# Code groups 2 to 4 stepped over 2048 columns, a new instruction order on ScalarE and VectorE, and a reworked tail

**Profile.** How to read it: one execution, slowest core, us unless ns; L and a number is a source line. 1 busy time by engine, 2 the same in 40 slices (tenths; PEclk the granted TensorE clock), 3 DMA queues, 4 the chain that set the end, 5 groups by cost and what they waited for, 6 DMA issues and landing times.

```text
span 141.7 us, 1929 instructions; the slowest of 8 cores (139.7 to 141.7 us)
## 1 busy us (share of the span) xinstructions
PE 121.7 (86%) x788; PEld 106.6 (75%) x788; DVE 90.5 (64%) x146; ACT 83.4 (59%) x101; POOL 14.4 (10%) x16
## 2 busy tenths in 40 slices
PE   0295899819999998649999999999999999998882
PEld 0240899819999998649999999999999544476761
DVE  0609898999899979999679590429943100038152
ACT  3819999999998999996999759000003100031210
POOL 0003000084000000000000000399000000000000
PEclk9999999885888888876888888888888888888887
DMA  3999999999999999999999998100000000000002
GB/s 110 261 254 331 330 323 333 341 291 355 337 316 362 325 321 353 285 341 335 310 268 342 319 251 312 47 0 0 5 0 0 0 0 0 5 0 0 0 0 74
DMA packets 7688, 27.77 MB, mean 196 GB/s; under 512 B 608, under 2 KB 1528, under 8 KB 7168
## 3 DMA queue, kind: packets, MB, share of 16 engines
q1 hardware_dynamic: 7296, 25.76, 56.7%
q0 software_dynamic: 384, 1.89, 4.0%
HBM read 27.39 MB, written 0.26 MB: 195 GB/s over the span
## 4 chain that ended last, share of the span: by engine, by line
PE 59%; ACT 22%; DVE 10%; DMA 6%; SPq 1%; issue 1%; DVEq 0%
ACT ring L348 20%; PE ps L657 17%; PE ps L615 13%; PE ps L630 11%; PE ps L717 9%; DVE ring L444 6%; DMA ring<-in_nf_q 6%; PE ps L710 2%; PE ps L759 2%; PE ps L744 2%; PE ps L674 2%; DVE ring L463 2%; PE ps L752 1%; ACT q_t L425 1%; PE ps L661 1%
## 5 line engine op out<-in xcount | busy, mean ns | idle before, releaser
L348 ACT ACTIVATE ring<-ring 128x1024 int32<-128x1024 int32 (+5 forms) x80 | 75.1, 1009 | 7.8 <-DMA ring<-in_nf_q 3.1
L444 DVE TENSOR_SCALAR ring<-ring 128x1024 int32<-128x1024 int32 (+5 forms) x74 | 45.8, 665 | 7.8 <-DMA ring<-in_nf_q 4.1
L615 PE MATMUL ps<-yt,ring 128*128 128x128 f32 x224 | 33.3, 325 | 6.8 <-DVE ring L463 3.5
L615 PEld LDWEIGHTS ps<-yt,ring 128*128 128x128 f32 x224 | 32.7, 239 | 7.4 <-DVE ring L463 3.9
L657 PE MATMUL ps<-x1t,w1g 128*128 128x128 f32 x88 | 19.6, 310 | 0.0
L657 PE MATMUL ps<-x1t,w1u 128*128 128x128 f32 x88 | 19.4, 308 | 0.0
L657 PEld LDWEIGHTS ps<-x1t,w1g 128*128 128x128 f32 x88 | 15.7, 223 | 0.2
L657 PEld LDWEIGHTS ps<-x1t,w1u 128*128 128x128 f32 x88 | 15.7, 223 | 0.0
L630 PE MATMUL ps<-ht,ring 128*128 128x128 f32 x112 | 15.5, 308 | 0.0
L630 PEld LDWEIGHTS ps<-ht,ring 128*128 128x128 f32 x112 | 15.2, 223 | 0.0
L717 PE MATMUL ps<-w1d,act_t 128*128 128x512 f32 (+1 forms) x22 | 12.4, 715 | 0.0
(11 more groups left out here) (60 smaller groups left out, 85.1 us busy)
## 6 DMA issues: line engine op xcount, KB each, us to landing
ring<-in_nf_q SPq DMA_DIRECT2D x10, 1024.0 KB, 19.8
w1g<-in_w_g SPq DMA_DIRECT2D x4, 704.0 KB, 24.1
w1u<-in_w_u SPq DMA_DIRECT2D x4, 704.0 KB, 24.2
w1d<-in_w_d SPq DMA_DIRECT2D x2, 1280.0 KB, 25.6
scale_dn<-in_sc_dn SPq DMA_DIRECT2D x1, 1792.0 KB, 23.8
consts<-in_rows SPq DMA_DIRECT2D x1, 1152.0 KB, 16.7
wqg<-in_wq_gu SPq DMA_DIRECT2D x1, 1024.0 KB, 16.6
scale_gu<-in_sc_gu SPq DMA_DIRECT2D x1, 896.0 KB, 21.7
```

The source lines that it names most:

```text
L348: act_.activation(code(g, h, written), code(g, h, read), ACT.Copy, scale=a, bias=b).then_inc(step_done[p], 1)
L444: dve.tensor_scalar(code(g, h, written), code(g, h, read), a, b, ALU.mult, ALU.add).then_inc(step_done[p], 1)
L615: mm = pe.matmul(ps[:, GU_BANKS[j], (slot + g) * P:(slot + g + 1) * P], w[:, (2 * k + g) * P:(2 * k + g + 1) * P], yt[:, k, :], start=(k = ...
```

**Starting point.**

| what | value |
|---|---|
| time, median of 3 runs | 143.59 us (143.28 to 144.03) |
| the profiled execution's own time | 143.53 us |
| its span on the slowest core | 141.7 us |
| TensorE busy | 121.7 us (86%) |
| VectorE busy | 90.5 us (64%) |
| ScalarE busy | 83.4 us (59%) |
| granted TensorE clock of the cores | 0.829 to 0.842 |
| chain that ended last, by engine | PE 59%, ACT 22%, DVE 10%, DMA 6% |
| last gate and up product of layer 1 ends | 68.00 us |
| down LoRA's rank 16 products on the chain (L710) | 1.15 + 1.15 + 0.89 us |
| last down product of layer 2 ends | 125.57 us |
| final add ends | 139.55 us |

**Computes.**

```python
# per row x[b]: (128, 512), all float32 unless said
w = L0_cond_weight[itok_B_3_7[b]]                        # (512, 512), gathered by id
y = x @ w.T
Wg, Wu, Wd = NF4_CODE[q] * absmax[block of 64]           # q int32 in 0..15; (1792, 512) twice and (512, 1792)
x1 = x + (silu(y @ Wg.T) * (y @ Wu.T)) @ Wd.T
# second layer: float FFN of width 1376 with rank 16 LoRA (adapter by itok_B_2_6[b], scale 0.5) on gate, up and down
a  = silu(lora(x1, W_gate)) * lora(x1, W_up)             # (128, 1376)
x2 = bfloat16(lora(a, W_down))
# third: int8-style FFN of width 256
qg, sg = quant(x2 * inv_gate); qu, su = quant(x2 * inv_up)     # scale = max|.|/127 of a row, round
i  = bfloat16(clip(silu(qg @ w_gate.T * sg * s_wgate) * (qu @ w_up.T * su * s_wup), -10, 10))
qi, si = quant(i * inv_inter)
out = x1 + qi @ w_down.T * si * s_wdown
```

**Patch.** Groups 2, 3 and 4 are stepped as one piece of 2048 columns; the other groups stay in two halves. `weights` still goes by the half, so groups 2 to 4 have each their 7 steps once and their scale twice. The loops that set the order of steps on ScalarE and VectorE become two written lists, in which the share of each engine and the places of the y copy, the SiLUs and the products with them are new. Group 1 comes in two loads with a semaphore each, its first ahead of the scale rows; x comes after group 3 and in a contiguous layout; the gather of the conditioning matrix waits for group 1's second load. The 32 filler products ahead of y are gone. The down LoRA's rank 16 products go to four column groups of TensorE (PSUM rows 0, 32, 64, 96) and VectorE adds the four. In the tail x2 is copied and scaled in halves, the gate's rounding goes to ScalarE, the turned tiles are copied in halves by both engines, and the two products interleave; VectorE splits the layer 3 weights after the products of the SiLUs and no longer ahead of them. The second k tile of layer 2 comes one down unit later.

```diff
+WHOLE = range(2, 5)
+PIECES = tuple((g, h) for g in range(GROUPS) for h in ((None,) if g in WHOLE else (0, 1)))
 
 QUADS = -(-FT // 4)
-WAIT_FOR_COND, WAIT_FOR_Q, WAIT_FOR_QI = 32, 10, 9
+TD_PARTS, TD_ROWS = 4, 32
+WAIT_FOR_Q, WAIT_FOR_QI = 8, 9
...
-        QT_BANK, QG_BANK, QI_BANK, OUT_BANKS = 0, 2, 4, (5, 7)
+        QT_BANKS, QG_BANK, QI_BANKS, OUT_BANKS = ((1, 4), (0, 5)), 2, (4, 1), (5, 7)
...
+        def code(p, dt):
+            g, h = PIECES[p]
+            view = ring if dt is F32 else ring.bitcast(I32)
+            return view[:, place(g, 0, GROUP) if h is None else place(g, h * half(g), (h + 1) * half(g))]
+
+        def half_code(i, dt):
+            g, h = divmod(i, 2)
             view = ring if dt is F32 else ring.bitcast(I32)
             return view[:, place(g, h * half(g), (h + 1) * half(g))]
+
+        def piece_of_half(i):
+            g, h = divmod(i, 2)
+            return PIECES.index((g, None if g in WHOLE else h))
...
-            sp.dma_start(ring.bitcast(I32)[:, 0:HEAD + half(0)], first).then_inc(first_in[0], 16)
-            sp.dma_start(code(0, 1, I32), nf_q[0][:, half(0):2 * half(0)]).then_inc(first_in[1], 16)
+            sp.dma_start(ring.bitcast(I32)[:, 0:HEAD + half(0)], first).then_inc(half_in[0], 16)
+            sp.dma_start(code(1, I32), nf_q[0][:, half(0):2 * half(0)]).then_inc(half_in[1], 16)
+            sp.dma_start(code(2, I32), nf_q[1]).then_inc(half_in[2], 16)
             sp.dma_start(spread_f[:], spread).then_inc(spread_in, 16)
-            sp.dma_start(scale_rows[:], sc_rows).then_inc(scale_rows_in, 16)
-            load_q(1)
+            sp.dma_start(scale_rows[:].rearrange("r (u n) -> r u n", u=SPREAD_UNITS), sc_rows.rearrange("u r n -> r u n")
+                         ).then_inc(scale_rows_in, 16)
+            sp.dma_start(code(3, I32), nf_q[2]).then_inc(half_in[3], 16)
             load_q(2)
-            sp.dma_start(xt[:], x_t.rearrange("k p s -> p k s")).then_inc(x_in, 16)
             load_q(3)
+            sp.dma_start(xt[:].rearrange("p k s -> p (k s)"), x_t).then_inc(x_in, 16)
             load_q(4)
             load_scales(0)
             load_q(5)
...
-            pool.wait_ge(q_in[1], 16)
+            pool.wait_ge(half_in[3], 16)
             gather(cond_f[:], cond_w, 0, cond_in)
...
+            def copy_y():
+                act_.wait_ge(pe_y, 1)
+                act_.activation(yt[:].rearrange("p k s -> p (k s)"), ps[:, Y_BANK, :], ACT.Copy, scale=CODE_UNIT
+                                ).then_inc(y_done, 1)
+
             act_.preload_act_table(ACT.Silu)
-            for g in range(SLOTS):
-                for i in range(FRONT):
-                    if (g, i) == Y_AT:
-                        act_.wait_ge(pe_y, 1)
-                        act_.activation(yt[:].rearrange("p k s -> p (k s)"), ps[:, Y_BANK, :], ACT.Copy, scale=CODE_UNIT
-                                        ).then_inc(y_done, 1)
-                    if (g, i) in SILU_AT:
-                        silu_h(SILU_AT[g, i])
-                    if g == 1 and i < BACK:
-                        step(1, FRONT + i)
-                    step(2 * g, i)
-                    if g >= 2 and i < BACK:
-                        step(2 * g - 1, FRONT + i)
-
+            step(0, 0)
+            step(0, 1)
+            step(0, 2)
+            step(1, 1)
+            step(1, 2)
+            step(1, 3)
+            step(1, 4)
+            step(2, 1)
+            step(2, 2)
+            step(3, 0)
+            step(3, 1)
+            step(3, 2)
+            step(4, 0)
+            step(4, 1)
+            step(4, 6)
+            step(5, 5)
+            step(6, 1)
+            copy_y()
+            step(7, 0)
+            step(8, 0)
+            step(6, 3)
+            silu_h(0)
...
-            act_.wait_ge(pe_td, 1)
+            act_.wait_ge(pe_td, TD_PARTS)
             act_.activation(act_t[FLAST:FLAST + RANK, FT - 1, :], ps[0:RANK, TD_BANK, 0:S], ACT.Copy, scale=0.5
-                            ).then_inc(td_done, 1)
+                            ).then_inc(td_part, 1)
 
             act_.wait_ge(pe_x2, 1)
-            act_.activation(x2b[:], ps[:, DOWN_BANK, :], ACT.Copy).then_inc(x2_done, 1)
+            for h in range(2):
+                n = slice(h * HALF, (h + 1) * HALF)
+                act_.activation(x2b[:, n], ps[:, DOWN_BANK, n], ACT.Copy).then_inc(x2_done, 1)
             act_.wait_ge(pe_x1, 1)
             act_.activation(x1_tok[:], ps[:, X1_BANK, :], ACT.Copy).then_inc(x1_tok_done, 1)
-            for g in range(2):
-                act_.wait_ge(pe_qt, g + 1)
-                act_.activation(q_t[:, g].rearrange("p k s -> p (k s)"), ps[:, QT_BANK + g, :], ACT.Copy,
-                                bias=-ROUND).then_inc(qt_done, 1)
+            act_.wait_ge(q_steps, 5)
+            act_.activation(xsm[:, 0, :], xsm[:, 0, :], ACT.Copy, scale=quant[:, 0, 2:3], bias=ROUND).then_inc(gate_ready, 1)
+
+            def turned(g, h):
+                act_.wait_ge(pe_qt, 2 * g + h + 1)
+                act_.activation(q_t[:, g, 2 * h:2 * h + 2, :].rearrange("p k s -> p (k s)"),
+                                ps[:, QT_BANKS[g][h], 0:HALF], ACT.Copy, bias=-ROUND).then_inc(qt_done, 1)
+
+            turned(0, 0)
+            turned(0, 1)
+            turned(1, 1)
             act_.wait_ge(pe_g, 1)
             act_.activation(gu_f[:, 0, :], ps[:, QG_BANK, 0:I1], ACT.Silu, scale=quant[:, 0, 1:2]).then_inc(g_silu, 1)
             act_.wait_ge(pe_qi, 1)
-            act_.activation(qi_t[:].rearrange("p k s -> p (k s)"), ps[:, QI_BANK, 0:IK * S], ACT.Copy,
-                            bias=-ROUND).then_inc(qi_done, 1)
+            act_.activation(qi_t[:, 0, :], ps[:, QI_BANKS[0], 0:S], ACT.Copy, bias=-ROUND).then_inc(qi_done, 1)
...
+                dve.wait_ge(step_done[piece_of_half(i)], len(CHAIN))
...
+            step(5, 4)
+            step(6, 0)
+            weights(4)
+            weights(5)
+            step(5, 6)
+            step(6, 2)
+            weights(6)
+            weights(7)
+            step(7, 1)
+            step(8, 1)
...
+            step(12, 2)
+            step(11, 4)
+            step(10, 6)
+            step(11, 5)
+            step(13, 2)
+            weights(13)
+            h_mul(5)
+            step(13, 3)
+            weights(14)
+            step(12, 6)
+            step(13, 5)
...
-            for k in range(HK):
-                parts(k, wqg, wqg_p, k)
-            for k in range(IK):
-                parts(HK + k, wqd, wqd_p, k)
-
             for i in range(QUADS):
                 a = act_t[:, quad(i)[0]:quad(i)[-1] + 1, :]
                 dve.wait_ge(a_silu, i + 1)
                 dve.tensor_tensor(a, a, quad_psum(i, 1), ALU.mult).then_inc(a_done, 1)
 
-            def quantise(xs, g, steps, first, ready):
+            for k in range(HK):
+                parts(k, wqg, wqg_p, k)
+
+            td = act_t[FLAST:FLAST + RANK, FT - 1, :]
+            for n in range(1, TD_PARTS):
+                dve.wait_ge(td_part, n)
+                dve.scalar_tensor_tensor(out=td, in0=ps[n * TD_ROWS:n * TD_ROWS + RANK, TD_BANK, 0:S], scalar=0.5, in1=td,
+                                         op0=ALU.mult, op1=ALU.add).then_inc(td_part if n < TD_PARTS - 1 else td_done, 1)
+
+            for k in range(IK):
+                parts(HK + k, wqd, wqd_p, k)
+
+            def smallest_step(xs, g, steps, first):
                 dve.wait_ge(steps, first)
                 dve.tensor_reduce(quant[:, g, 0:1], xs, AX_X, ALU.max, apply_absolute_value=True).then_inc(steps, 1)
                 dve.wait_ge(steps, first + 1)
                 dve.tensor_scalar(quant[:, g, 1:2], quant[:, g, 0:1], 1.0 / QMAX, 1e-8, ALU.mult, ALU.max).then_inc(steps, 1)
                 dve.wait_ge(steps, first + 2)
                 dve.reciprocal(quant[:, g, 2:3], quant[:, g, 1:2]).then_inc(steps, 1)
-                dve.wait_ge(steps, first + 3)
+
+            def rounded(xs, g, steps, last, ready):
+                dve.wait_ge(steps, last)
                 dve.tensor_scalar(xs, xs, quant[:, g, 2:3], ROUND, ALU.mult, ALU.add).then_inc(ready, 1)
 
             dve.wait_ge(rows_in, 16)
-            dve.wait_ge(x2_done, 1)
-            dve.tensor_tensor(xsm[:, 0, :], x2b[:], inv_g, ALU.mult).then_inc(q_steps, 1)
-            quantise(xsm[:, 0, :], 0, q_steps, 1, q_ready)
+            for h in range(2):
+                n = slice(h * HALF, (h + 1) * HALF)
+                dve.wait_ge(x2_done, h + 1)
+                dve.tensor_tensor(xsm[:, 0, n], x2b[:, n], inv_g[:, n], ALU.mult).then_inc(q_steps, 1)
+            smallest_step(xsm[:, 0, :], 0, q_steps, 2)
             dve.tensor_tensor(xsm[:, 1, :], x2b[:], inv_u, ALU.mult).then_inc(xs_u_done, 1)
-            quantise(xsm[:, 1, :], 1, xs_u_done, 1, q_ready)
+            smallest_step(xsm[:, 1, :], 1, xs_u_done, 1)
+            rounded(xsm[:, 1, :], 1, xs_u_done, 4, up_ready)
+            dve.wait_ge(pe_qt, 3)
```

(214 more changed lines are left out.)

47 lines of the change are left out of this document (20 added, 27 removed).

**Effect.** Faster: a run takes 5.4% less time than it did.

The changed kernel takes 136.02 us (135.44 to 136.44, 4 runs) against 143.55 (143.28 to 144.03) on the same chip: ratio 0.9459, 95% interval 0.9423 to 0.9495. The profiled execution took 136.44 us with spans of 132.4 to 134.6; before they were 139.7 to 141.7.

The account below looks back on a forecast made before the run. Bound: ScalarE and VectorE step work holding the first layer's gate and up products, then TensorE. Start 2.2 + wait 3.5 + slow products 1.5 + LoRA 1.5 + tail 1 = 9.7, less 0.7, is 9.0: 134.6 us, range 131.5 to 138.0.

Parts of the forecast that it names:

- That TensorE, without waits behind 62 us, passes every microsecond on: From 62 us to the layer 3 tail TensorE never waits, so gate and up products ending sooner shorten the kernel equally.
- The size of a merged step: Weight steps in groups 2 to 4: 2048 columns take about 1.89 us on ScalarE and 1.21 on VectorE.
- The saving: Merging steps removes 21 column-independent parts of about 205 ns (ScalarE) and 161 ns (VectorE), near 1.9 us on each engine.
- Loading group 1 in halves: At the start, both engines stand about 3.1 us for group 1's megabyte; loading it in halves saves about 2.5 us.
- y's copy: Ahead of the first gate products: copy at about 28.5 us, 2.2 sooner, with TensorE the limit from y on.
- Those weights: The last gate weights of the first layer, supplied by ScalarE and VectorE, should come 4 to 5 us sooner.
- TensorE's wait for weights: During the first layer's gate and up products TensorE stands 3.5 us for weights; the whole wait disappears.
- The slow products behind it: The first 32 products after the wait took 5.84 us, the next 32 4.27; without the pause about 1.5 us goes.
- LoRA and tail: Down LoRA's 3.2 us of products shrink by about 1.5 if column groups overlap; tail's halves and interleaving save about 1.
- The written order: Hand-written step order on ScalarE and VectorE: brings in waits, charged at about 0.7 us.
- The case against: Wide steps idle both engines 5 us, slow y and first products cost 5, LoRA overlap fails: about 145 us; slower 0.03.

**Why the prediction was right, and where its steps missed.**

Forecast were 134.6 us, in a range from 131.5 to 138.0; measured were 136.0. The main cause of the 7.5 us gained: the step work of ScalarE and VectorE delivers the last gate and up weights 2.8 us sooner (62.12 to 59.32 us), and on the slowest core TensorE runs the last 32 products in 4.66 us and not 5.84, since its granted clock no longer falls to 0.50 behind the wait; that is 4.0 of the 7.2 us on that core's chain. The down LoRA brings 2.0 and the tail 1.5, less 0.4 of small losses. On chips with a higher clock, with merged steps, earlier loads and the removal of the fillers all taken back, the second layer's first product moved from 67.0 back to 70.5 us and the kernel took 3.3 us more: these three edits carry the front.

- **That TensorE, without waits behind 62 us, passes every microsecond on** held: after the gate and up products the chain stayed on TensorE until the tail. It held because of this chip's clock and because the split of the layer 3 weights was moved. With every core near full clock the changed kernel takes 127.3 us, and 135.2 to 135.9 with the split put back ahead of VectorE's products with the SiLUs; TensorE then waits 3.0 to 7.2 us for VectorE, which does the split first, which waits for a transfer, and behind the pause its clock stands at 0.50, so that the first eight down products take 5.0 to 6.4 us and not 3.6. The prediction gave the move no price: on cores at 0.86 it changed little (median spans of 133.1 and 133.4 us), near full clock it is worth about 8 us, the largest single part of the gain there.
- **The size of a merged step** (over 2048 columns, 1.89 us on ScalarE and 1.21 on VectorE forecast) held: 1.906 and 1.224. The saving did not reach the supply whole: with each wide step issued as two of 1024 columns, the second layer started 1.0 us later and the kernel took 1.2 us more, against 1.9 forecast. The Trainium skill, page "VectorE: DVE Perf Modes", section "The TRN2 errata — SBUF-src ops pay a fixed extra latency per instruction", says that these engines pay a fixed cost per instruction and that larger tiles spread it; the traces agree, 1061 ns for 1024 columns and 1906 for 2048 on ScalarE.
- **Loading group 1 in halves, 2.5 us:** nearly as forecast, but not on both engines. With group 1 back in one load behind the scale rows, and x again ahead of group 3, the kernel took 3.0 us more at the high clock. ScalarE's wait for codes went from 3.1 to 1.1 us; VectorE's from 4.1 (3.4 and 0.7) to 1.7, and a new one of 2.5 us for the scale rows came, which now land at 10.0 us and not 6.1.
- **The step that failed is y's copy, forecast 2.2 us sooner, with TensorE as the limit from there on.** The copy came later, 31.6 us and not 30.4 in the median of the cores, 2.2 later on the slowest. On most cores its place in ScalarE's order, behind nine steps of 1.91 us (all seven of group 2 and one each of groups 3 and 4; the printed change leaves out `step(4, 2)` to `step(4, 5)`), sets it; on the slowest it waited for y, whose 32 products started at 26.13, when the conditioning matrix landed, and took 6.67 us without fillers ahead of them where they had taken 4.16. TensorE made it up, 30.6 us from its first gate product to its last and not 36.8: 4.4 by faster products, 1.8 by shorter waits. It could, because the date of the last weights and not TensorE's start sets the end of these products; y counts only where ScalarE, whose steps make these weights, has to stand for it, as it did for 1.6 to 3.5 us with the fillers put back. Those weights were forecast 4 to 5 us sooner and came 2.8 sooner.
- **TensorE's wait for weights, 3.5 us, was to disappear;** 1.6 of it stayed on the slowest core, and on two others, at a clock of 0.89 to 0.91, 4.2 and 3.7 us: a faster TensorE waits longer for weights that come at a given date (on another chip 2.4 to 4.2 us on cores near full clock, 0.8 to 1.0 on cores at 0.86). **The slow products behind it** were sized at 1.5 us and gave 1.2. Together y, the wait and the slow products were to give 7.2 us and gave 4.0.
- **LoRA and tail** were undersized: 1.5 us forecast and 2.0 measured for the LoRA, 1.0 forecast and 1.5 measured for the tail. With the LoRA's products back in one column group the kernel took 1.3 us more near full clock, and cores at 0.86 took 2.2 more. The Trainium skill, page "TensorE: Matmul & The Clock Gate", section "Part 3: Packing small matmuls — row/col tiling", has a speedup of 2.38 for three column tiles, with 32 weight columns each and 512 columns streamed; this case's four, with 16 and 128, took 1.16 us for 3.19, a factor of 2.75. The three adds on VectorE stayed hidden (0.94 us under the last down products). The tail was not undone by itself; its 1.5 us are read from the two traces, both at 0.81.
- **The written order** had no term of its own, rightly: with merged steps, loads and fillers all put back and only the order, the LoRA and the tail left as changed, the second layer started at 70.5 us, where the kernel before without fillers had 70.0 under a like clock and the changed one 67.0. It was charged 0.7 us of new waits; the waits of ScalarE and VectorE for each other, up to 62 us on the slowest core, fell instead from 3.1 to 0.8.
- **The case against,** several microseconds of idle engines from wide steps, and a slow y, came true in its second half only: y's products took 6.67 us and not 4.16, but the wide steps left the engines no more idle.

The errors partly cancelled: 3.2 us too much for the front of the kernel on one side, LoRA and tail 1.0 too little on the other, and a charge of 0.7 of which only 0.4 came; in all 7.5 us and not 9.0. With LoRA and tail as forecast the time would have been about 137.0 us by these figures, still inside the range but 1 us from its edge.

**What to carry to other kernels.**

When a supply of elementwise work feeds TensorE, fewer and wider instructions and an earlier first load are worth what the last unit's date moves, not the sum of what each engine saves: 1.9 us of fixed parts moved it by about 1. Look in each engine's fixed order for work that waits on a late transfer and stands ahead of work on the critical path; it may be free at one clock and cost 8 us at another. Count a long pause of TensorE with the slow products behind it: here 3 to 7 us of waiting cost 1.4 to 2.8 us more. A filler loop is right for one landing order: when a load is moved, the fillers start later and can delay what they were to warm up.

**What the runs showed of the hardware that was not expected.**

- The granted clock differs by chip and, within one execution, by pairs of cores: cores 2, 3, 6 and 7 at 0.86 with spans of 133.0 to 133.3 us, cores 0, 1, 4 and 5 at 0.96 to 1.0 with 124.2 to 125.2, same kernel, same run. The Trainium skill, page "TensorE: Matmul & The Clock Gate", section "Part 1: The HAM clock gate", has a limiter at 13/16 of the clock that takes a whole die; the level agrees (0.81 on core 2 in the stretches from 44 us on), the whole die does not always: here both dies (cores 0 to 3 and 4 to 7) were split, though in two other executions of the same kernel cores 0 to 3 were at 0.85 to 0.87 and the rest at 0.96 or more. The measurement decides. Why the chips differ was not found.
- A recorded clock of 1.00 is not always the speed of the products: y's ran 11 to 2 us at 28 us, after 10 us of idle time, and the gate and up products 20 to 2 us at 34 us, both at 1.00. The Trainium skill, page "TensorE: Matmul & The Clock Gate", section "Part 1: The HAM clock gate", gives an idle array 1.2 GHz and a busy one 2.4; the ratio of 11 to 20 agrees.
- A faster clock can leave a kernel no faster: the changed kernel with the split ahead had spans of 130.7 to 133.4 us at 0.95 to 0.99 and mostly 132.6 to 134.4 at 0.86.
- In the kernel before, VectorE's split of the layer 3 weights (tiles of 128x512) took 1.49 us for a cast and 1.64 for a subtraction while GpSimd scaled the same weights, and 0.42 and 0.69 behind it.
- The clock can fall late in the run too: in the changed kernel with the split ahead, after pauses of 3.0 to 7.2 us, all eight cores stood at 0.50 from 104 to 106 us and at 1.00 again from 112 on.
